# A three-bank PSUM ring for tables, maxima and turned maxima in an eight-core attention kernel

### What does this kernel compute?

```python
x = x + recurrence(layernorm(x))
x = x + ffn(layernorm(x))
# attention, on layernorm(x); b=16, s=1024, d=256, 16 heads, w=128
content = jnp.einsum('bhik,bhjk->bhij', q, k) / scale
offsets = jnp.clip(idx[None, :] - idx[:, None], -w, w) + w
rp = jnp.einsum('bhik,rk->bhir', q, Wr) + br
pos = jnp.take_along_axis(rp, offsets, axis=-1)
attn = jax.nn.softmax(content + pos, axis=-1)
out = jnp.einsum('bhij,bhjk->bhik', attn, v)
x = x + out
x = x + ffn(layernorm(x))
```

### What does the change do?

One rotation over three banks (the former table bank and the two maxima banks) now serves tables, maxima and turned maxima in their program order; each use waits for the use three places earlier to be read. The values' products move from between the two maxima to behind both in most steps. The output copy, output turning and normalisation move from steps 2, 3 and 4 to steps 1, 2 and 2. ScalarE always takes a table ahead of its exponential. Where a round has no maxima, the two heads' scores are issued side by side.

```diff
+    VALUES = {(4, 1): (0, 0), (6, 3): (0, 1), (8, 3): (0, 2), (10, 3): (0, 3), (12, 3): (0, 4), (14, 2): (0, 5),
+              (15, 3): (0, 6), (0, 3): (-1, NTI - 1)}
+
+    def plan_banks(self):
+        self.at = {}
+        for n in range(-2, self.chip.npairs + 1):
+            for s in range(STEPS):
+                p, w = self.max_of(n, s)
+                if n == -2 and p != 0:
+                    continue
+                if s in self.TURNS and self.on(n + 1):
+                    self.at["row", n + 1, self.TURNS.index(s)] = len(self.at)
+                if s % HP == 1 and self.on(n + 2):
+                    self.at["table", n + 2, s // HP] = len(self.at)
+                if self.on(p):
+                    for hh in range(HP):
+                        self.at["max", p * STEPS + w, hh] = len(self.at)
+        self.order = list(self.at)
+
+    def bank_of(self, *item):
+        chip = self.chip
+        if item not in self.at:
+            return (chip.o_bank, chip.tab_bank)[item[2] % 2]
+        return (chip.tab_bank, *chip.mx_bank)[self.at[item] % 3]
+
+    def wait_bank(self, pe, *item):
...
+        kind, a, b = self.order[k - 3]
+        if kind == "max":
+            pe.wait_ge(self.mx_done, a * HP + b + 1)
+        elif kind == "table":
+            pe.wait_ge(self.tab_taken, a * NTI + b + 1)
+        else:
+            pe.wait_ge(self.mrow_set, a * 2 + b + 1)
# act_steps
-            if s == 2 and self.on(n - 1):
+            if s == 1 and self.on(n - 1):
# dve_steps: reduce_maxima
             if near:
+                wait_pos(dve, self.mx_done, (p * STEPS + w - 1) * HP + hh + 1)
# dve_steps: normalise
-                    if s == 4 and hh == 0 and self.on(n - 1):
-                        normalise(n - 1)
-            elif s == 4 and self.on(n - 1):
+            if s == 2 and self.on(n - 1):
                 normalise(n - 1)
# pe_steps: maxima
-            wait_pos(pe, self.mx_done, (p * STEPS + w - 1) * HP + hh + 1)
+            self.wait_bank(pe, "max", p * STEPS + w, hh)
+            bank = self.bank_of("max", p * STEPS + w, hh)
# pe_steps: the order in a step
+            if s in self.TURNS and self.on(n + 1):
+                turn_maxima(n + 1, self.TURNS.index(s))
+            if s % HP == 1 and self.on(n + 2):
+                table(n + 2, s // HP)
             if self.on(n):
...
                     turn_windows(s, hh)
-            if s % HP == 1 and self.on(n + 2):
...
-                table(n + 2, s // HP)
-            side_by_side(maxima(p, w, 0) if self.on(p) else (), scores(s, 1) if self.on(n) else ())
-            if s == 3 and self.on(n - 1):
-                outputs(n - 1)
-            for d, jt in self.values_at(s):
-                if self.on(n + d):
-                    values(n + d, jt)
-            side_by_side(scores(s, 0) if self.on(n) else (), maxima(p, w, 1) if self.on(p) else ())
+            values_here(s, 1)
+            if self.on(p):
+                side_by_side(maxima(p, w, 0), scores(s, 1) if self.on(n) else ())
+                values_here(s, 2)
+                side_by_side(scores(s, 0) if self.on(n) else (), maxima(p, w, 1))
+            elif self.on(n):
+                side_by_side(scores(s, 1), scores(s, 0))
+                values_here(s, 2)
+            values_here(s, 3)
+            if s == 2 and self.on(n - 1):
+                outputs(n - 1)
```

More of the change, by code:

```diff
@@ L1016, in __init__ @@
                                              for n in ("tab_written", "win_loaded")]
+        self.plan_banks()
     def on(self, n):
@@ L1035, in max_of @@
         return (n + 1, s + MLEAD) if s + MLEAD < STEPS else (n + 2, s + MLEAD - STEPS)
[L1037 to L1050, removed]
+    VALUES = {(4, 1): (0, 0), (6, 3): (0, 1), (8, 3): (0, 2), (10, 3): (0, 3), (12, 3): (0, 4), (14, 2): (0, 5),
[21 more added lines that the diff above has]
+    def wait_bank(self, pe, *item):
+        if item not in self.at:
+            wait_pos(pe, self.tab_taken, item[2] - 1)
+            return
+        k = self.at[item]
+        if k == 0:
+            pe.wait_ge(self.tab_taken, item[2])
+        if k < 3:
+            return
+        kind, a, b = self.order[k - 3]
[5 more added lines that the diff above has]
+            pe.wait_ge(self.mrow_set, a * 2 + b + 1)
     def sp_start(self, sp):
@@ L1207, in take_table @@
             wait_pos(act, self.tab_written[d], written)
-            act.activation(self.tab[c % TGS][:].rearrange("p h r -> p (h r)"), self.table_bank(p, c)[:], ACT.Identity)\
+            act.activation(self.tab[c % TGS][:].rearrange("p h r -> p (h r)"), self.bank_of("table", p, c)[:], ACT.Identity)\
                .then_inc(self.tab_taken, 1)
@@ L1219, in act_steps @@
                 self.act_select(act, n + NSL)
-            table_here = s % HP == 1 and self.on(n + 2)
-            turned = s - 1 in self.TURNS
-            if table_here and not turned:
+            if s % HP == 1 and self.on(n + 2):
                 take_table(n + 2, s // HP)
@@ L1228, in act_steps @@
                 act.activation(self.pt[:, s % PTS, :], self.chip.st[s % 2][:], ACT.Exp).then_inc(self.exp_done, 1)
-            if table_here and turned:
-                take_table(n + 2, s // HP)
             yield
@@ L1272, in reduce_maxima @@
             dst = self.parts[i // NT][:, hh, i % NT, :]
+            bank = self.bank_of("max", p * STEPS + w, hh)
             def cols(js):
-                return chip.mx_bank[hh][:, (js[0] - kh * NT) * P:(js[-1] + 1 - kh * NT) * P]
+                return bank[:, (js[0] - kh * NT) * P:(js[-1] + 1 - kh * NT) * P]
             if kh == 0 and hh == 0:
@@ L1296, in set_mrow @@
             row = self.qs[p % NQ][:, h * CH:(h + 1) * CH]
-            dve.tensor_tensor(row, chip.tab_bank[:], row, ALU.add).then_inc(self.mrow_set, 1)
+            dve.tensor_tensor(row, self.bank_of("row", p, h)[:], row, ALU.add).then_inc(self.mrow_set, 1)
         def normalise(p):
@@ L1357, in maxima @@
             for at, (v, ca, cb) in enumerate(runs):
-                mm = pe.matmul(chip.mx_bank[hh][:, ca:cb], q[r0:r0 + ROWS, i * P:(i + 1) * P],
+                mm = pe.matmul(bank[:, ca:cb], q[r0:r0 + ROWS, i * P:(i + 1) * P],
                                k[r0:r0 + ROWS, v, j0 + ca:j0 + cb], start=(at == 0), stop=True, skip_group_check=True)
@@ L1397, in table, with turn_maxima @@
                 pe.wait_ge(self.q_loaded[p % NQ], (p // NQ + 1) * 6 * 16)
-            wait_pos(pe, self.tab_taken, self.tables_before(p, i))
-            pe.matmul(self.table_bank(p, i)[:], qs[p % NQ][:, i * P:(i + 1) * P], self.wt[:], start=True, stop=True)\
+            self.wait_bank(pe, "table", p, i)
+            pe.matmul(self.bank_of("table", p, i)[:], qs[p % NQ][:, i * P:(i + 1) * P], self.wt[:], start=True, stop=True)\
               .then_inc(self.tab_ready, 1)
-        def turn_maxima(p, h, tables):
+        def turn_maxima(p, h):
             pe.wait_ge(self.mneg_done, p * 2 + h + 1)
-            pe.wait_ge(self.tab_taken, tables)
+            self.wait_bank(pe, "row", p, h)
+            bank = self.bank_of("row", p, h)
             for t in range(NT):
-                mm = pe.matmul(chip.tab_bank[:, t * P:(t + 1) * P], self.mneg[h][:, t, :], chip.ident_h[:],
+                mm = pe.matmul(bank[:, t * P:(t + 1) * P], self.mneg[h][:, t, :], chip.ident_h[:],
                                start=True, stop=True, skip_group_check=True)
@@ L1433, in outputs, with values_here @@
             mm.then_inc(self.out_ready, 1)
+        def values_here(s, place):
+            if (s, place) in self.VALUES:
+                d, jt = self.VALUES[s, place]
+                if self.on(n + d):
+                    values(n + d, jt)
         if n == 0:
@@ L1438, in pe_steps @@
             p, w = self.max_of(n, s)
-            turn = s in self.TURNS and self.on(n + 1)
-            if turn:
-                turn_maxima(n + 1, self.TURNS.index(s), min(n + 2, chip.npairs) * NTI + (s // HP if self.on(n + 2) else 0))
+            if s in self.TURNS and self.on(n + 1):
+                turn_maxima(n + 1, self.TURNS.index(s))
+            if s % HP == 1 and self.on(n + 2):
+                table(n + 2, s // HP)
             if self.on(n):
@@ L1447, in pe_steps @@
                     turn_windows(s, hh)
-            if s % HP == 1 and self.on(n + 2):
-                if n >= -1 and s - 1 in self.TURNS:
-                    pe.wait_ge(self.mrow_set, (n + 1) * 2 + self.TURNS.index(s - 1) + 1)
-                table(n + 2, s // HP)
-            if (p, w) == (0, 0):
-                self.pe_before_maxima(pe)
-            side_by_side(maxima(p, w, 0) if self.on(p) else (), scores(s, 1) if self.on(n) else ())
-            if s == 3 and self.on(n - 1):
+            values_here(s, 1)
+            if self.on(p):
+                if (p, w) == (0, 0):
+                    self.pe_before_maxima(pe)
+                side_by_side(maxima(p, w, 0), scores(s, 1) if self.on(n) else ())
[6 more added lines that the diff above has]
```

(5 more changed lines are left out.)

### Where does the old version spend its time?

One profiled execution on the slowest core, in us unless ns is written; L12 is line 12 of the kernel. 1 busy time (PEld: TensorE's weight loads), 2 busy tenths in 40 slices (PEclk: granted clock), 3 DMA queues, 4 the chain that ended last, 5 costly groups with the idle time before them and its releaser, 6 DMA issues.

```text
span 789.1 us, 13804 instructions; the slowest of 8 cores (781.0 to 789.1 us)
## 1 busy us (share of the span) xinstructions
PE 674.4 (85%) x4720; PEld 289.9 (37%) x4720; DVE 603.7 (77%) x1660; ACT 455.0 (58%) x591; POOL 292.3 (37%) x364
## 2 busy tenths in 40 slices
PE   2367587875879899999999999999999999999876
PEld 1134345452522433333333333333333333334454
DVE  3676879777476878878878878878878878882795
ACT  3635455442513466667667667667667667657543
POOL 2325343443732333334334334434424424211532
PEclk9779989796955999999999999999999999999988
DMA  7301001103597778678679687688678687600011
GB/s 210 106 4 54 1 27 65 47 31 94 153 277 201 208 218 226 174 218 230 168 227 227 175 221 214 187 224 226 170 228 216 175 233 210 165 1 1 1 54 53
DMA packets 100906, 116.78 MB, mean 148 GB/s; under 512 B 8736, under 2 KB 94052, under 8 KB 100836
## 3 DMA queue, kind: packets, MB, share of 16 engines
q1 hardware_dynamic: 100836, 115.90, 53.4%
HBM read 69.42 MB, written 46.40 MB: 147 GB/s over the span
## 4 chain that ended last, share of the span: by engine, by line
PE 60%; DVE 23%; ACT 6%; issue 5%; POOL 4%; DMA 1%; DVEq 0%; ACTq 0%; POOLq 0%
PE o_bank L1420 16%; PE mx_bank L1358 12%; PE st L1369 10%; PE st L1381 7%; DVE parts L1285 5%; PE st L126 4%; PE tab_bank L1399 3%; DVE late L191 2%; DVE biased L1282 2%; DVE res L336 2%; ACT late L278 1%; PE tab_bank L1406 1%; POOL late L287 1%; PE st L200 1%; ACT early L1208 1%
## 5 line engine op out<-in xcount | busy, mean ns | idle before, releaser
L1228 ACT ACTIVATE late<-st 128x1024 f32<-128x1024 f32 x256 | 262.4, 1027 | 154.2 <-PE st L1381 154.2
L1285 DVE TENSOR_REDUCE parts<-mx_bank 128x1 f32<-128x512 f32 (+3 forms) x512 | 248.9, 502 | 16.8 <-PE mx_bank L1358 13.4
L1358 PE MATMUL mx_bank<-early 55*128 55x512 f16 (+3 forms) x704 | 194.8, 333 | 12.4 <-DVE parts L1285 8.1
L1190 POOL TENSOR_TENSOR early<-early 128x256 f32<-128x256 f32 x128 | 78.8, 615 | 286.0 <-ACT early L1208 283.8
L1381 PE MATMUL st<-early 55*128 55x384 f16 (+3 forms) x896 | 184.1, 290 | 0.0
L1420 PE MATMUL o_bank<-late,early 128*32 128x512 f32 x1024 | 136.4, 605 | 0.1
L1282 DVE CUSTOM_DVE_ANT_0 biased<-mx_bank,early 128x256 bf16<-128x256 f32 (+2 forms) x220 | 98.4, 447 | 45.8 <-PE mx_bank L1358 44.1
L1193 POOL TENSOR_TENSOR early<-early 128x256 f32<-128x256 f32 x128 | 94.2, 736 | 10.0
L1381 PEld LDWEIGHTS st<-early 55*128 55x128 f16 x896 | 51.3, 94 | 112.3 <-issue 112.2
L1369 PE MATMUL st<-ident,early 128*128 128x128 f32 x484 | 90.4, 291 | 2.6 <-ACT late L1228 2.0
L1358 PEld LDWEIGHTS mx_bank<-early 55*128 55x128 f16 x704 | 50.9, 94 | 110.7 <-DVE parts L1285 65.0
(11 more groups left out here) (168 smaller groups left out, 838.6 us busy)
## 6 DMA issues: line engine op xcount, KB each, us to landing
early<-scr_tab SPq DMA_DIRECT2D x88, 384.0 KB, 4.7
scr_tab<-early SPq DMA_DIRECT2D x128, 256.0 KB, 3.5
late<-scr_tab SPq DMA_DIRECT2D x40, 384.0 KB, 5.1
early<-scr_k SPq DMA_DIRECT2D x96, 64.0 KB, 3.9
scr_v<-late SPq DMA_DIRECT2D x4, 1024.0 KB, 4.9
early<-scr_v SPq DMA_DIRECT2D x16, 256.0 KB, 4.2
early<-in_x SPq DMA_DIRECT2D x4, 512.0 KB, 5.6
scr_tab<-early SPq DMA_DIRECT2D x2, 1024.0 KB, 6.9
```

The source lines that it names most:

```text
L1190: pool.tensor_tensor(self.step[:], self.above[:].unsqueeze(1).to_broadcast([P, HP, P]), tail[:, :, P - 1:P].to_broadcast([P, HP, P]), ALU. ...
L1228: act.activation(self.pt[:, s % PTS, :], self.chip.st[s % 2][:], ACT.Exp).then_inc(self.exp_done, 1)
L1285: dve.tensor_reduce(dst[:, kh:kh + 1], cols(far), AX_X, ALU.max, negate=True).then_inc(self.mx_done, 1)
L1358: mm = pe.matmul(chip.mx_bank[hh][:, ca:cb], q[r0:r0 + ROWS, i * P:(i + 1) * P], k[r0:r0 + ROWS, v, j0 + ca:j0 + cb], start=(at == 0), sto ...
```

### How long did it take before?

| | |
|---|---|
| time, median of 3 runs | 790.41 us (787.84 to 791.51) |
| profiled execution: time | 790.87 us |
| its span on the slowest core | 789.1 us |
| busy over the span: PE, DVE, ACT, POOL | 85%, 77%, 58%, 37% |
| 480 to 520 us: busy PE, DVE, ACT, POOL | 39.01, 33.13, 26.58, 16.18 of 40 us |
| 480 to 520 us: granted TensorE clock, DMA busy share | 1.00, 0.82 |
| DMA busy share in the stretches of 40 us from 320 to 680 us | 0.69 to 0.82 |
| one exponential of a step (128x1024) on ACT, mean | 1,027 ns |
| one table copy (128x512) on ACT, mean | 597 ns |

### Did it help?

The edit saved 4.0% of the run time.

The kernel after takes 758.4 us (755.89 to 760.52 us, 4 runs) against 789.33 us for the kernel before: a ratio of 0.9603, with a 95% interval of 0.9581 to 0.9625. In some executions one die or both show a lower granted clock and the time is longer; the times and ratios given here leave those executions out.

A forecast was written before the change was run, and what follows sets the result against it. VectorE was to become the limit: 3.2 us saved per pair, 26.6 us left, over about fifteen pairs gives 48 us; with about 2 us from the last pair's scores, 50 us, so 740 us, range 724 to 764 us.

The forecast's parts named there:

- 3.2 us off each pair of heads: Steady part: a pair of heads falls from 29.8 to 26.6 us; about fifteen pairs give 48 us.
- TensorE's full row was largely waiting: Steady part: TensorE looks full, but much of that is waiting inside the modelled ends.
- most of VectorE's 4.8 us of idle time would go: Per pair: VectorE's waits for score maxima from TensorE, 4.1 and 0.7 us, mostly vanish.
- VectorE would become the limit: Steady part: with its waits mostly gone, VectorE limits; about 25.0 of 29.8 us per pair are its own work.
- the ring covers the values: After a step without values, VectorE's 1.3 to 1.5 us of queued work cover 1.07 us of values and the table.
- The caps: At 26.6 us per pair DMA nears 0.92 busy; late windows may hold VectorE, and ScalarE's table copies may too.
- The way to a slower time: Shared ring: TensorE waits 0.6 us at each of eight tables per pair, 862 us; chance of slower 0.05.
- The paired scores of the last pair: Last pair of heads: issuing its scores paired may save about 2 us more.

### Why was the prediction right in direction and range, and too low by 18 us?

**Direction: right. Size: 31 us instead of 50.** The forecast took 3.2 us off each pair of heads; the traces show 1.95 us (29.79 to 27.84 us), and about fifteen pairs make the difference of 18 to 19 us. That the time still lies in the range is in part luck: the forecast counted waits of VectorE, and only 0.8 of their 4.8 us went, while most of the gain is about 1.3 us of TensorE's own time per pair, for which it had no term.

**The main cause is the new order on TensorE, and the ring is what lets it pay.** TensorE's own time is here the sum of its stretches of one kind of matmul, each taken at the shortest that any trace shows for it between like neighbours; the rest of a period is waiting. From the kernel before to the kernel after it falls from 27.3 to 26.1 us per pair, and the waiting from 2.5 to 1.8 us. With VectorE's reductions cut to one tile of 128 columns in both kernels ("light maxima"), the old kernel takes 772.1 us and the new one 738.8 us, still 33.3 us apart. So the difference isn't made of waiting for VectorE. Per pair these two take 28.91 and 26.64 us. Of these 2.27 us, about 1.3 are again TensorE's own time: two blocks of scores and maximum together take 0.54 us, but 0.32 us each when the values stand between them, and a table costs 0.04 us less in front of the windows than behind them. About 1.0 us is waiting on ScalarE: the scores now end ahead of the 1 us of values, so that exponentials and table copies start earlier. In the new kernel with light maxima, putting five of the eight value products back between the blocks showed both: it took 17 us more and the period rose by 1.7 us, 0.5 us of it TensorE's own and 1.2 us waits on ScalarE.

**The step that failed: that TensorE's full row was largely waiting, that most of VectorE's 4.8 us of idle time would go, and that VectorE would become the limit.** TensorE waited 2.5 us of 29.8, and its own 27.3 us were more than VectorE's 25.0 us, so VectorE's idle time was mostly slack. After the change it is 4.0 us, and TensorE's own 26.1 us still stand above VectorE's 23.8 us (27.84 less 4.0). Measured against the same kernel with light maxima, VectorE's work cost 0.88 us per pair before (29.79 less 28.91) and costs 1.20 us after (27.84 less 26.64): this share grew. The forecast priced VectorE's idle time as if TensorE could be shortened by it.

**That the ring covers the values: half right.** The ring in the old order took 13 us off the kernel before and left a pair at 28.91 us, which is as short as that order gets with light maxima. The new order with one bank for each half took 3 us off, and none of it in the period (29.83 us): TensorE's own time fell to 26.1 us, but the waiting rose to 3.8 us. Together they gave 31 us, about twice the sum. Queued reductions do carry VectorE across the 1.0 us of values, but the forecast 1.3 to 1.5 us of them do not last until its next maximum, as the forecast counted only the values and a table: with the window turnings and the maximum itself, 2.0 us pass in one step from the start of the values to VectorE's next reduction, and it stands idle for 0.57 us of them.

**The caps.** The DMA engines' busy share rose from 0.75 to 0.89 over a pair, near the forecast 0.92, but in that pair VectorE waited for TensorE alone, never for a window. The way to a slower time was that maxima in the shared banks wait for ScalarE's table copies. In the kernel before, the turned maxima wait behind a copy 16 times, 5.9 us in all; in the kernel after twice, 1.4 us at most on any core. The coupling exists all the same: with light maxima and five value products back between the blocks, both turned maxima and two maxima of a pair stood behind a copy.

**The paired scores of the last pair** were put at 2 us. From the last turning of maxima to the end the kernel takes 2.4 us less (86.6 and 84.2 us, medians of the eight cores, at the same granted clock of 0.93); on the cores with a clock of 0.94 it takes 86.1 to 86.4 us before and 80.6 to 80.8 us after. The ring in the old order leaves 86.8 us there, so the gain is not the ring's. The pairing was not tried alone, so its share stays open.

The Trainium skill, page "Trainium Kernel Development and Optimization", section "Performance Expectations", calls matmul busy time "a bad metric for how close a kernel is to roofline, because matmuls are pipelined". The trace agrees that this row hides waiting: TensorE shows 28.95 us busy of 29.79, of which 27.3 are its own. But a row that is nearly full may also be nearly all work; here the spaces between starts told the two apart.

### What carries over to other kernels?

Before idle time of an engine is priced as gain, add up the other engine's own time from the spaces between its starts: here TensorE's 27.3 us stood above VectorE's 25.0 us, and no removed wait could bring the period under it. Count the changes between kinds of matmuls as work, and put the products whose results another engine waits for ahead of a long product that nobody waits for. A change of order and a change of buffers can each give little alone (3 and 13 us here) and much together (31 us), so a part that fails alone should not be dropped for that.

### What was not expected of the hardware?

A change between kinds of matmuls costs time that no wait shows: a block on 55 rows set apart by 32-column products takes 0.32 us instead of 0.27 us, and a table's product of 512 columns 0.31 us between window turnings and scores instead of 0.23 us behind the values; the window turnings behind it then take 0.04 us more. Going from the old order to the new took the changes from 60 to 52 per pair.

Equal work at the end of a kernel can differ by some 4 us with the granted clock. From the last turning to the end, the kernel after with light maxima took 84.4 us and the same with the table behind the windows 80.6 us (medians of the eight cores), at 0.89 and 0.94 over the last 84 us of the slowest core. Within one execution of the first, four cores at 0.89 took 84.7 to 84.8 us, and two at 0.94 took 80.7 and 81.9 us.
